# Graph attention in one block of a four-layer kernel: scores with the attending row on partitions, two exponentials instead of a piecewise linear step, probabilities turned on TensorE, batches unrolled

## The chip, the cores and the metric

One Trainium2 chip, one of its NeuronCores. The metric is the device time of one execution in microseconds, the median of three runs for the kernel before. All data are 32-bit floats.

## The reference, cut to what matters

Four graph layers run one after the other on x of 16 batches, 512 nodes, 128 features, each followed by a residual sum and a layer norm. The change touches the second layer alone:

```python
Wh = jnp.einsum('bnf,fo->bno', h, W)          # 16 x 512 x 128
a1, a2 = (a[:Fout, 0], a[Fout:, 0])
s1 = Wh @ a1
s2 = Wh @ a2
e = s1[:, :, None] + s2[:, None, :]           # 16 x 512 x 512
e = jnp.where(e >= 0, e, ALPHA * e)           # ALPHA = 0.2
e = jnp.where(adj_matrix[None] == 0, -jnp.inf, e)
attention = jax.nn.softmax(e, axis=-1)
h_prime = jnp.einsum('bij,bjo->bio', attention, Wh)
```

## The kernel before, in words

`program` runs its stages one after the other, each as a block in which every engine has its own instruction stream: load, the graph Laplacian and its eigenvectors (the long part, up to about 3611 us), with the diffusion layer inside it, then `attend` (the layer above), `filter_spectrum`, `edge_attend`. There is no planner: the order of each engine's work is the order of the code, and semaphores join them. P is 128, N is 512, C is 4 (chunks of 128 nodes), B is 16, F is 128.

`attend` starts with the layer norm of the stage before (DVE and ACT), then DVE prepares masks (`away`, L1324, and `awayT`, L1325: 0 where an edge is, -1e30 elsewhere) and the weights (L1328 to L1333). The 16 batches follow, the first, second and last two written out and the others in a hardware loop of two batches a turn (`batches`). For each batch:

- ACT copies x to `xs` (L1295), TensorE transposes it (L1256), ACT copies the result to `xT` (L1301), TensorE makes `Wh` with two more columns for s1 and s2 (L1261), a row of s2 spread over all partitions (L1263) and one of s1 (L1265); ACT copies `Wh` to `wh` (L1304).
- DVE finds the row maximum of s2 under the mask (L1351, four), adds s1 and applies the piecewise linear step to this maximum (L1354, L1355), and writes the maxima on diagonals (L1357), which TensorE spreads to a row (L1273). DVE then builds the scores with the *attended* node on the partitions (L1360, four), applies the piecewise linear step to them (L1365, four), finishes the batch before (L1339, L1343: divide by the sum and add to x), and subtracts the row of maxima (L1372, four).
- ACT takes the exponential (L1312, four). As the attended node is on the partitions, the result `pr` is at once the weight operand for TensorE's 16 matmuls (L1279, 32 records, as each such product is two), whose output holds the weighted sum and, by a column of ones, the sum of the probabilities.

In each engine's stream the projection of batch b + 1 stands ahead of the rest of batch b. Then comes the norm of the layer (L1173 to L1199), and the next stage.

Of the kernel before, what the change touches and what calls it, by code (L numbers as in the profile page):

```python
# [6 lines left out]
F32 = mybir.dt.float32  # L7
# [4 lines left out]
P = 128  # L12
N = 512
# [54 lines left out]
def sems(nc, ctx, names):  # L68
    return [ctx.enter_context(nc.semaphore(n)) for n in names.split()]
# [1134 lines left out]
def after(eng, sem, count):  # L1204

    if not isinstance(count, int) or count > 0:
        eng.wait_ge(sem, count)
# [13 lines left out]
def attend(nc, m):  # L1221

    with ExitStack() as ctx:
        (step, prep, prep_taken, prep2, ready, staged, xT_ready, xT_taken, proj_ready, proj_taken, m_ready, s1_used,
         mrow_ready, scores_ready, probs_ready, out_ready, out_taken, rec_ready) = sems(
            nc, ctx, "a_step a_prep a_prep_taken a_prep2 a_ready a_staged a_xT_ready a_xT_taken a_proj_ready "
                     "a_proj_taken a_m_ready a_s1_used a_mrow_ready a_scores_ready a_probs_ready a_out_ready a_out_taken a_rec_ready")
        sb = lambda n, *s: ctx.enter_context(nc.sbuf_tensor("a_" + n, [P, *s], F32))
        away, awayT = sb("away", C, N), sb("awayT", C, N)  # L1230
        WT, wcat, s1w, s2w = sb("WT", F), sb("wcat", F + 2), sb("s1w", P), sb("s2w", P)
        xs, xT = sb("xs", C, F), sb("xT", N)
        wh = sb("wh", 2, C, F + 3)
        s1, mx, mm, rec = sb("s1", C), sb("mx", C), sb("mm", C), sb("rec", C)
        diag, scr, sc = sb("diag", C, P), sb("scr", C, N), sb("sc", C, N)
        pr = sb("pr", C, N)
        tp = ctx.enter_context(nc.psum_tensor("a_tp", [P, C, P], F32))
        whp = ctx.enter_context(nc.psum_tensor("a_wh_ps", [P, C, 2 * P], F32))
        rows = ctx.enter_context(nc.psum_tensor("a_rows", [P, 3, N], F32))
        outp = ctx.enter_context(nc.psum_tensor("a_out", [P, C, 2 * P], F32))  # L1240
        norm = Norm(nc, ctx, m, "a_norm")
        block = ctx.enter_context(nc.Block())
        PER = 4

        @block.tensor
        def _(pe):
            nc.tensor.transpose(tp[:, 0, :], m.w["L1_gnn_W"][:], m.ident[:]).then_inc(prep, 1)
            pe.wait_ge(prep_taken, 1)
            for q in range(2):
                t = nc.tensor.matmul(whp[:, 0, q:q + 1], WT[:], m.w["L1_gnn_a"][:, q:q + 1], start=True, stop=True)  # L1250
            t.then_inc(prep2, 1)

            def project(b, u):
                pe.wait_ge(staged, b + 1)
                for c in range(C):
                    t = nc.tensor.transpose(tp[:, c, :], xs[:, c, :], m.ident[:])  # L1256
                t.then_inc(xT_ready, 1)
                pe.wait_ge(xT_taken, b + 1)
                after(pe, proj_taken, b)
                for c in range(C):  # L1260
                    nc.tensor.matmul(whp[:, c, 0:F + 2], xT[:, c * P:(c + 1) * P], wcat[:], start=True, stop=True)  # L1261
                after(pe, m_ready, b)
                nc.tensor.matmul(rows[:, 1, :], s2w[:], xT[:], start=True, stop=True)  # L1263
                after(pe, s1_used, b)
                nc.tensor.matmul(rows[:, 0, :], s1w[:], xT[:], start=True, stop=True).then_inc(proj_ready, 1)  # L1265

            def batch(b, u):
                if not isinstance(b, int) or b < B - 1:
                    project(b + 1, 1 - u)
                pe.wait_ge(m_ready, b + 1)  # L1270
                after(pe, scores_ready, b * C)
                for c in range(C):
                    t = nc.tensor.matmul(rows[:, 2, c * P:(c + 1) * P], m.ones[:], diag[:, c, :], start=True, stop=True)  # L1273
                t.then_inc(mrow_ready, 1)
                pe.wait_ge(probs_ready, (b + 1) * C)
                after(pe, out_taken, b)
                for r in range(C):
                    for c in range(C):
                        t = nc.tensor.matmul(outp[:, r, 0:F + 3], pr[:, c, r * P:(r + 1) * P], wh[:, u, c, :],  # L1279
                                             start=(c == 0), stop=(c == C - 1))  # L1280
                t.then_inc(out_ready, 1)

            pe.wait_ge(ready, 1)
            project(0, 0)
            batches(pe, batch, B - 1)

        @block.scalar
        def _(act):
            norm.scalar(act)
            act.wait_ge(ready, 1)  # L1290

            def stage(b, u):

                after(act, xT_ready, b)
                nc.scalar.activation(xs[:].rearrange("p c f -> p (c f)"), m.x[:, b].rearrange("p c f -> p (c f)")  # L1295
                                     if isinstance(b, int) else
                                     m.x[:, bass.ds(b, 1), :, :].rearrange("p o c f -> p (o c f)"), ACT.Copy).then_inc(staged, 1)

            def project(b, u):
                act.wait_ge(xT_ready, b + 1)  # L1300
                nc.scalar.activation(xT[:].rearrange("p (c n) -> p c n", c=C), tp[:], ACT.Copy).then_inc(xT_taken, 1)  # L1301
                act.wait_ge(proj_ready, b + 1)
                after(act, out_ready, b - 1)
                nc.scalar.activation(wh[:, u, :, 0:F + 2], whp[:, :, 0:F + 2], ACT.Copy).then_inc(proj_taken, 1)  # L1304

            def batch(b, u):
                if not isinstance(b, int) or b < B - 1:
                    stage(b + 1, 1 - u)
                    project(b + 1, 1 - u)
                for c in range(C):  # L1310
                    act.wait_ge(scores_ready, b * C + (c + 1))
                    nc.scalar.activation(pr[:, c, :], pr[:, c, :], ACT.Exp).then_inc(probs_ready, 1)  # L1312

            stage(0, 0)
            project(0, 0)
            batches(act, batch, B - 1)
            norm.scalar(act)

        @block.vector
        def _(dve):  # L1320
# [1 line left out]
            norm.vector(dve)  # L1322
            do = Steps(dve, step)
            v.tensor_scalar(away[:], m.adj[:], 0.0, -1e30, ALU.is_equal, ALU.mult)  # L1324
            v.tensor_scalar(awayT[:], m.adjT[:], 0.0, -1e30, ALU.is_equal, ALU.mult)  # L1325
            v.memset(wh[:, :, :, F + 2:F + 3], 1.0)
            dve.wait_ge(prep, 1)
            v.tensor_copy(wcat[:, 0:F], m.w["L1_gnn_W"][:])  # L1328
            v.tensor_copy(WT[:], tp[:, 0, :]).then_inc(prep_taken, 1)
            dve.wait_ge(prep2, 1)  # L1330
            do(v.tensor_copy(wcat[:, F:F + 2], whp[:, 0, 0:2]))
            v.tensor_scalar(s1w[:], m.ones[:], wcat[:, F:F + 1], None, ALU.mult)
            v.tensor_scalar(s2w[:], m.ones[:], wcat[:, F + 1:F + 2], None, ALU.mult).then_inc(ready, 1)  # L1333
            base = do.n

            def finish(b, u):

                dve.wait_ge(out_ready, b + 1)
                v.reciprocal(rec[:], outp[:, :, F + 2]).then_inc(rec_ready, 1)  # L1339
                dve.wait_ge(rec_ready, b + 1)  # L1340
                for c in range(C):
                    o = m.x[:, b, c, :] if isinstance(b, int) else m.x[:, bass.ds(b, 1), c, :].rearrange("p o f -> p (o f)")
                    t = v.scalar_tensor_tensor(o, outp[:, c, 0:F], rec[:, c:c + 1], o, ALU.mult, ALU.add)  # L1343
                t.then_inc(out_taken, 1)

            def batch(b, u):
                lp = Steps(dve, step, b * PER + base)
                dve.wait_ge(proj_taken, b + 1)
                v.tensor_copy(s1[:], wh[:, u, :, F])
                for c in range(C):  # L1350
                    t = v.tensor_tensor_reduce(scr[:, c, :], away[:, c, :], rows[:, 1, :], 1.0, -3e38, ALU.add, ALU.max,  # L1351
                                               mx[:, c:c + 1])
                lp(t)
                lp(v.tensor_tensor(mx[:], mx[:], s1[:], ALU.add))  # L1354
                lp(v.scalar_tensor_tensor(mm[:], mx[:], 0.2, mx[:], ALU.mult, ALU.max))  # L1355
                for c in range(C):
                    t = v.tensor_scalar(diag[:, c, :], m.ident[:], mm[:, c:c + 1], None, ALU.mult)  # L1357
                t.then_inc(m_ready, 1)
                for c in range(C):
                    t = v.scalar_tensor_tensor(sc[:, c, :], rows[:, 0, :], wh[:, u, c, F + 1:F + 2], awayT[:, c, :],  # L1360
                                               ALU.add, ALU.add)
                t.then_inc(s1_used, 1)
                dve.wait_ge(s1_used, b + 1)
                for c in range(C):
                    t = v.scalar_tensor_tensor(sc[:, c, :], sc[:, c, :], 0.2, sc[:, c, :], ALU.mult, ALU.max)  # L1365
                lp(t)
                assert lp.n == PER
                if not isinstance(b, int) or b > 0:
                    finish(b - 1, 1 - u)
                dve.wait_ge(mrow_ready, b + 1)  # L1370
                for c in range(C):
                    v.tensor_tensor(pr[:, c, :], sc[:, c, :], rows[:, 2, :], ALU.subtract).then_inc(scores_ready, 1)  # L1372

            batches(dve, batch, B - 1)
            finish(B - 1, (B - 1) % 2)
            dve.wait_ge(out_taken, B)
            norm.vector(dve)

# [433 lines left out]
```

## Time and profile before

| what | value |
|---|---|
| median of 3 runs | 4371.05 us (4370.43 to 4371.77) |
| the profiled execution's own time | 4372.59 us |
| its span, first to last instruction | 4369.5 us |
| VectorE (DVE) busy | 3368.4 us, 77% |
| TensorE (PE) busy | 2968.4 us, 68% |
| ScalarE (ACT) busy | 930.0 us, 21% |
| mean granted TensorE clock | 0.667 of full |

### The profile page before, as it was taken

All of it is one profiled execution on the core that took longest, in us unless ns stands there. A gap on an engine that the chain in (4) does not pass through costs nothing. (4 is left out here: it accounts for less than half of the span.)

```text
span 4369.5 us, 81639 instructions
## 1 busy us (share of the span) xinstructions
PE 2968.4 (68%) x21390; PEld 2151.6 (49%) x21390; DVE 3368.4 (77%) x19528; ACT 930.0 (21%) x3812; POOL 1213.4 (28%) x5213
## 2 busy tenths in 40 slices
PE   4787877777766665655346754668888864759694
PEld 3666666666655454444224432334444444647572
DVE  6888888888888888888687888889699738961553
ACT  1221222222233333333111110111111102321201
POOL 2545455555555555555200110000000000000000
PEclk6555555555555555555568877888999967879777
DMA  1000000000000000000110000000000000000001
GB/s 59 2 2 2 2 2 2 2 2 2 2 1 2 1 2 1 1 1 1 44 39 1 1 0 0 0 0 1 0 1 0 1 0 1 0 0 0 0 1 39
DMA packets 22431, 24.06 MB, mean 6 GB/s; under 512 B 2192, under 2 KB 20624, under 8 KB 21520
## 3 DMA queue, kind: packets, MB, share of 16 engines
q1 hardware_dynamic: 22032, 19.47, 1.4%
q8 instruction: 161, 2.64, 0.3%
q14 instruction: 238, 1.95, 0.1%
HBM read 15.28 MB, written 4.19 MB: 4 GB/s over the span
## 5 line engine op out<-in xcount | busy, mean ns | idle before, releaser
L302 PE MATMUL h_sums<-h_P,ones 128*128 128x60 f32 (+3 forms) x1020 | 315.3, 404 | 244.5 <-DVE h_P L488 165.9
L725 PE MATMUL d_acc<-d_h,U 128*128 128x512 f32 x1024 | 474.2, 607 | 0.0
L310 PE MATMUL h_axp<-h_XV,ident 128*128 128x64 f32 x1018 | 337.4, 435 | 182.9 <-POOL h_XV L354 182.9
L283 PE MATMUL h_sums<-h_parts,ones 128*128 128x19 f32 (+2 forms) x1020 | 315.3, 399 | 186.9 <-DVE h_parts L441 165.2
L787 POOL TENSOR_TENSOR m_c_mid<-m_c_m,m_halves 128x4 f32<-128x4 f32 x90 | 90.6, 1007 | 1217.6 <-DVE m_c_m L976 1217.6
L302 PEld LDWEIGHTS h_sums<-h_P,ones 128*128 128x128 f32 x1020 | 254.9, 310 | 305.2 <-issue 305.2
L291 PE MATMUL h_axp<-h_XV,x 128*128 128x4 bf16 x11514 | 388.5, 169 | 16.8 <-DVE h_CX L452 15.5
L283 PEld LDWEIGHTS h_sums<-h_parts,ones 128*128 128x128 f32 x1020 | 256.5, 312 | 272.7 <-DVE h_parts L441 232.9
L310 PEld LDWEIGHTS h_axp<-h_XV,ident 128*128 128x128 f32 x1018 | 254.7, 311 | 265.8 <-DVE h_y L526 216.8
L340 POOL TENSOR_TENSOR h_root<-urow,h_halves 128x1 f32<-128x1 f32 x510 | 277.1, 543 | 382.7 <-DVE urow L493 382.7
L291 PEld LDWEIGHTS h_axp<-h_XV,x 128*128 128x128 bf16 x11514 | 362.4, 105 | 34.0 <-DVE h_CX L452 24.9
L839 DVE RECIPROCAL m_work<-m_work 128x8 f32<-128x8 f32 (+8 forms) x99 | 296.2, 2992 | 3.4
L725 PEld LDWEIGHTS d_acc<-d_h,U 128*128 128x128 f32 x1024 | 190.5, 196 | 192.2 <-issue 192.2
L361 ACT ACTIVATE h_ntau<-h_EE 128x1 f32<-128x1 f32 x510 | 101.4, 199 | 845.5 <-DVE h_EE L524 836.3
L401 ACT ACTIVATE h_XV<-h_XV,urow 128x1 f32<-128x1 f32 x382 | 133.7, 381 | 566.0 <-DVE urow L506 566.0
L748 ACT ACTIVATE d_h<-d_acc 128x512 f32<-128x512 f32 x128 | 76.4, 597 | 585.6 <-PE d_acc L732 525.8
L493 DVE COPY urow<-h_sums 128x2 f32<-128x2 f32 x510 | 80.7, 158 | 124.7 <-PE h_sums L283 123.5
L1515 POOL COPY e_xs<-x 128x512 f32<-128x512 f32 x1 | 0.6, 610 | 632.9 <-POOLq L1382 632.9
L529 DVE SCALAR_TENSOR_TENSOR h_zp<-h_y,h_EE,below 128x4 f32<-128x4 f32 (+3 forms) x510 | 125.5, 246 | 53.2
L729 PEld LDWEIGHTS d_acc<-Wst,d_hT 128*128 128x128 f32 x1024 | 134.4, 192 | 61.2 <-issue 61.2
L330 POOL TENSOR_TENSOR h_XV<-h_XV 128x4 f32<-128x4 f32 (+3 forms) x510 | 100.1, 196 | 204.6 <-DVE h_XV L550 182.2
L354 POOL TENSOR_TENSOR h_XV<-h_sa,h_y 128x4 f32<-128x4 f32 (+3 forms) x510 | 99.7, 196 | 202.1 <-DVE h_y L526 202.1
(499 smaller groups left out, 7389.1 us busy)
## 6 DMA issues: line engine op xcount, KB each, us to landing
cut<-in_c_cut SPq DMA_DIRECT2D x1, 4608.0 KB, 13.7
x<-in_x SPq DMA_DIRECT2D x16, 256.0 KB, 5.3
out<-x SPq DMA_DIRECT2D x16, 256.0 KB, 3.7
adj<-in_adj SPq DMA_DIRECT2D x1, 1024.0 KB, 5.2
below<-in_c_below SPq DMA_DIRECT2D x1, 1024.0 KB, 7.6
neps<-in_c_neps SPq DMA_DIRECT2D x1, 1024.0 KB, 8.9
UT<-in_c_ramp SPq DMA_DIRECT2D x1, 1024.0 KB, 10.7
same<-in_c_same SPq DMA_DIRECT2D x1, 448.0 KB, 10.3
```

The source lines that it names most:

```text
L283: nc.tensor.matmul(PS1[:, lo:hi], m.ones[:], parts[:, lo:hi], start=True, stop=True).then_inc(sums_ready, 1)
L291: t = nc.tensor.matmul(AX4[:, r, :], part[:, c, r * P:(r + 1) * P], XVb[:, c, 2 * XS + 1::68], start=(c == c0 and i == 0), stop=(c == C - ...
L302: nc.tensor.matmul(PS2[:, :, T1 * c0:], m.ones[:], P2[:, :, c0:, :].rearrange("p i c t -> p i (c t)"), start=True, stop=True).then_inc(pv_ ...
L310: nc.tensor.matmul(sides(PSE), m.ident[:, r:r + 1].broadcast_to([P, P]), sides(XV[:, cr, 0:2 * RIGHT]), start=True, stop=True).then_inc(ro ...
L330: do(g.tensor_tensor(XV[:, c0:, RS], XV[:, c0:, XS], XVb[:, c0:, 2 * XS + 1], ALU.subtract))
L340: g.tensor_tensor(root[:], TT[:, k, 4:5], halves[:], ALU.pow).then_inc(root_done, 1)
L361: copy = lambda out, in_, **k: nc.scalar.activation(out, in_, ACT.Copy, **k)
L401: t = nc.scalar.activation(XV[:, c, vslot(k):vslot(k) + 1], XV[:, c, ES:ES + 1], ACT.Identity, scale=TT[:, k, 3:4], bias=XV[:, c, XS:XS + 1])
L529: zp_done = do.send(v.scalar_tensor_tensor(zp[:, c0:C], y[:, c0:C], EE[:, k, 3:4], column(m.below, k + 1)[:, c0:C], ALU.mult, ALU.mult))
L725: nc.tensor.matmul(self.acc[:], m.mixT[:, c, r * P:(r + 1) * P], src[:, :, c, :], start=(c == 0), stop=False, skip_group_check=True)
L729: nc.tensor.matmul(self.acc[:, j, :], self.hT[:, j, :], (m.Wst if t else m.fcT)[:], start=(t == 0 and j == 0), stop=False, skip_group_chec ...
L839: do(v.reciprocal(work[:, :, 0:W], work[:, :, 0:W]))
```

## The change

All in `attend`. The scores are built with the *attending* node on the partitions, where s1 and the maximum are values per partition. As exp grows with its argument and the step is the larger of e and 0.2 e, ACT takes exp(s2 + mask + s1 - m) and exp(0.2 (s2 + mask) + 0.2 s1 - m), and DVE keeps the larger of the two. The masked s2 row that the maximum instruction writes anyway is the input of both. The probabilities then have the wrong side on the partitions, so TensorE transposes them in four groups of four blocks (two PSUM buffers, `turn`), and ACT copies each group to `pT`.

Gone are `awayT`, `s1w`, the copy `xs`, the row of s1, the diagonals and their row, the score and step instructions on DVE and the subtraction. `wh` has three buffers, `sc`, `pr` and the new `shift` two. All 16 batches are written out, with a new order on every engine. Cut to its core:

```diff
 PE  def project(b):
-        pe.wait_ge(staged, b + 1)
+        after(pe, xT_taken, b)
         for c in range(C):
-            t = nc.tensor.transpose(tp[:, c, :], xs[:, c, :], m.ident[:])
+            t = nc.tensor.transpose(tp[:, c, :], m.x[:, b, c, :], m.ident[:])
         t.then_inc(xT_ready, 1)
         pe.wait_ge(xT_taken, b + 1)
         after(pe, proj_taken, b)
         for c in range(C):
             nc.tensor.matmul(whp[:, c, 0:F + 2], xT[:, c * P:(c + 1) * P], wcat[:], start=True, stop=True)
         after(pe, m_ready, b)
-        nc.tensor.matmul(rows[:, 1, :], s2w[:], xT[:], start=True, stop=True)
-        after(pe, s1_used, b)
-        nc.tensor.matmul(rows[:, 0, :], s1w[:], xT[:], start=True, stop=True).then_inc(proj_ready, 1)
+        nc.tensor.matmul(s2row[:], s2w[:], xT[:], start=True, stop=True).then_inc(proj_ready, 1)
+    def gather(b):
+        pe.wait_ge(probs_ready, (b + 1) * C)
+        for j in range(C):
+            after(pe, pT_taken, b * C + j - 1)
+            for r in range(C):
+                t = nc.tensor.transpose(turn[:, j % 2, r * P:(r + 1) * P], pr[:, b % 2, r, j * P:(j + 1) * P], m.ident[:])
+            t.then_inc(pT_ready, 1)
+        after(pe, out_taken, b)
+        pe.wait_ge(pT_taken, (b + 1) * C)
+        for r in range(C):
+            for c in range(C):
+                t = nc.tensor.matmul(outp[:, r, 0:F + 3], pT[:, c, r * P:(r + 1) * P], wh[:, b % BUF, c, :], ...)
+        t.then_inc(out_ready, 1)
+    for b in range(B):
+        if b + 1 < B: project(b + 1)
+        if b: gather(b - 1)
+    gather(B - 1)
 ACT
+    def turned(b):
+        for j in range(C):
+            act.wait_ge(pT_ready, b * C + j + 1)
+            if j == 0: after(act, out_ready, b)
+            nc.scalar.activation(pT[:, j, :], turn[:, j % 2, :], ACT.Copy).then_inc(pT_taken, 1)
+    def weigh(b):
+        act.wait_ge(m_ready, b + 1)
+        after(act, pT_ready, (b - 1) * C)
+        for c in range(C):
+            s = shift[:, b % 2]
+            nc.scalar.activation(pr[:, b % 2, c, :], sc[:, b % 2, c, :], ACT.Exp, bias=s[:, 0, c:c + 1])
+            nc.scalar.activation(sc[:, b % 2, c, :], sc[:, b % 2, c, :], ACT.Exp, scale=0.2,
+                                 bias=s[:, 1, c:c + 1]).then_inc(exp_ready, 1)
+    for b in range(B):
+        if b + 1 < B: project(b + 1)
+        if b: turned(b - 1)
+        weigh(b)
+    turned(B - 1)
 DVE
+    def score(b):
+        s1 = wh[:, b % BUF, :, F]
+        dve.wait_ge(proj_taken, b + 1)
+        for c in range(C):
+            t = v.tensor_tensor_reduce(sc[:, b % 2, c, :], away[:, c, :], s2row[:], 1.0, -3e38, ALU.add, ALU.max, mx[:, c:c + 1])
+        do(t)
+        do(v.tensor_tensor(mx[:], mx[:], s1, ALU.add))
+        do(v.scalar_tensor_tensor(mm[:], mx[:], 0.2, mx[:], ALU.mult, ALU.max))
+        v.tensor_tensor(shift[:, b % 2, 0, :], s1, mm[:], ALU.subtract)
+        v.scalar_tensor_tensor(shift[:, b % 2, 1, :], s1, 0.2, mm[:], ALU.mult, ALU.subtract).then_inc(m_ready, 1)
+    def larger(b):
+        for c in range(C):
+            dve.wait_ge(exp_ready, b * C + c + 1)
+            v.tensor_tensor(pr[:, b % 2, c, :], pr[:, b % 2, c, :], sc[:, b % 2, c, :], ALU.max).then_inc(probs_ready, 1)
+        dve.wait_ge(probs_ready, (b + 1) * C)
+    for b in range(B):
+        if b: larger(b - 1)
+        if b > 1: finish(b - 2)
+        score(b)
+    larger(B - 1)
+    finish(B - 2)
+    finish(B - 1)
```

`finish` does what it did. ACT's `project` keeps its two copies, the second of which now waits for the output of three batches earlier.

## Rows read from the trace of the kernel before

**Rows 1.** The stage by windows: us, busy us (instructions) by engine, PEclk is the granted clock

```profile
3649.00:3874.70 225.70, 155.28 (x880) 133.62 (x880) 201.90 (x513) 67.04 (x111) 0.00 (x0) 0.86 0.00 0
```

**Rows 2.** The stage's instruction groups: busy us, mean ns | idle before them and its releaser

```profile
L1360 DVE SCALAR_TENSOR_TENSOR a_sc<-a_rows,a_wh,a_awayT 128x512 f32<-128x512 f32 x64 | 43.5, 743 | 0.0
L1351 DVE CUSTOM_DVE_ANT_0 a_scr<-a_away,a_rows 128x512 f32<-128x512 f32 x64 | 40.1, 681 | 0.0
L1365 DVE SCALAR_TENSOR_TENSOR a_sc<-a_sc 128x512 f32<-128x512 f32 x64 | 39.9, 685 | 0.5
L1372 DVE TENSOR_TENSOR a_pr<-a_sc,a_rows 128x512 f32<-128x512 f32 x64 | 39.7, 682 | 11.7 <-PE a_rows L1273 11.7
L1312 ACT ACTIVATE a_pr<-a_pr 128x512 f32<-128x512 f32 x64 | 38.8, 629 | 24.6 <-DVE a_pr L1372 24.6
```

**Rows 3.** Timeline of one batch: start us, us, engine line operation [idle before, releaser]

```profile
3755.09 2.48 DVE L1372 TENSOR_TENSOR a_pr<-a_sc,a_rows 128x512 f32<-128x512 f32 x4 [0.69 <-PE a_rows L1273]
...
3757.56 0.68 DVE L1351 CUSTOM_DVE_ANT_0 a_scr<-a_away,a_rows 128x512 f32<-128x512 f32 x1
...
3758.29 5.52 PE L1279 MATMUL a_out<-a_wh,a_pr 128*128 128x131 f32 x32 [3.23 <-ACT a_pr L1312]
...
3760.51 0.88 DVE L1357 TENSOR_SCALAR a_diag<-ident,a_mm 128x128 f32<-128x128 f32 x4
...
3763.65 0.60 PE L1256 MATMUL a_tp<-ident,a_xs 128*128 128x128 f32 x4
...
3766.93 1.12 DVE L1343 SCALAR_TENSOR_TENSOR x<-a_out,a_rec,x 128x128 f32 x4 [0.17 <-DVE a_rec L1339]
...
3768.82 1.29 DVE L1372 TENSOR_TENSOR a_pr<-a_sc,a_rows 128x512 f32<-128x512 f32 x2 [0.76 <-PE a_rows L1273]
```

**Rows 4.** A copy without and with a bias per partition, and the start-to-start distance, ACT

```profile
3917.92 0.69 ACT L1445 ACTIVATE f_hid<-f_hid_ps,w_L_gnn_b 128x512 f32<-128x512 f32 x1 [4.54 <-PE f_hid_ps L1418]
3918.51 0.62 ACT L1435 ACTIVATE f_xs<-x 128x512 f32 x1
3919.03 0.59 ACT L1442 ACTIVATE f_agg<-f_agg_ps 128x512 f32<-128x512 f32 x1
```

**Rows 5.** The stage's start, from the masks to the first scores, in the timeline

```profile
3638.04 1.22 DVE L1325 TENSOR_SCALAR a_awayT<-adjT 128x2048 f32<-128x2048 f32 x1
...
3641.11 0.28 DVE L1333 TENSOR_SCALAR a_s2w<-ones,a_wcat 128x128 f32<-128x128 f32 x1
...
3642.20 1.09 PE L1256 MATMUL a_tp<-ident,a_xs 128*128 128x128 f32 x4 [1.52 <-ACT a_xs L1295]
...
3649.00 0.68 DVE L1351 CUSTOM_DVE_ANT_0 a_scr<-a_away,a_rows 128x512 f32<-128x512 f32 x1
...
3652.88 1.13 PE L1263 MATMUL a_rows<-a_xT,a_s2w 128*128 128x512 f32 x2 [0.91 <-DVE a_diag L1357]
...
3657.30 1.28 ACT L1312 ACT_TABLE_LOAD   x1
```

**Rows 6.** Granted clock, the last number but two, over one batch and around 16 transposes

```profile
3755.10:3758.30 3.20, 0.01 (x1) 0.01 (x1) 3.20 (x8) 2.48 (x5) 0.00 (x0) 1.00 0.00 0
...
3759.50:3762.90 3.40, 3.40 (x18) 3.40 (x17) 3.29 (x11) 0.00 (x0) 0.00 (x0) 0.50 0.00 0
3762.90:3769.70 6.80, 5.11 (x32) 3.73 (x31) 5.80 (x13) 1.36 (x3) 0.00 (x0) 1.00 0.00 0
...
3605.90:3609.30 3.40, 1.97 (x16) 1.73 (x16) 1.27 (x3) 0.00 (x0) 0.00 (x0) 1.00 0.00 0
3609.30:3612.70 3.40, 0.30 (x1) 0.14 (x1) 2.86 (x9) 0.00 (x0) 0.00 (x0) 1.00 0.01 2
```

**Rows 7.** 128x512 products of TensorE at half clock, in the timeline

```profile
3568.04 3.62 PE L1102 MATMUL b_ps<-b_z,b_vT 128*128 128x512 f32 x4
```

**Rows 8.** The stage's end: outputs of the last batch, and the norm, in the timeline

```profile
3866.79 6.45 PE L1279 MATMUL a_out<-a_wh,a_pr 128*128 128x131 f32 x32 [6.33 <-ACT a_pr L1312]
...
3874.66 12.47 DVE L1173 BATCH_NORM_STATS2 a_norm_stats<-x 128x6 f32<-128x128 f32 x64
```

More of the change, by code:

```diff
@@ L1221, in attend @@
 def attend(nc, m):
+    BUF = 3
     with ExitStack() as ctx:
[L1225 to L1228, printed above, removed]
+        (step, prep, prep_taken, ready, xT_ready, xT_taken, proj_ready, proj_taken, m_ready, exp_ready, probs_ready,
+         pT_ready, pT_taken, out_ready, out_taken, rec_ready) = sems(
+            nc, ctx, "a_step a_prep a_prep_taken a_ready a_xT_ready a_xT_taken a_proj_ready a_proj_taken a_m_ready a_exp_ready "
+                     "a_probs_ready a_pT_ready a_pT_taken a_out_ready a_out_taken a_rec_ready")
         sb = lambda n, *s: ctx.enter_context(nc.sbuf_tensor("a_" + n, [P, *s], F32))
[L1230 to L1236, printed above, removed]
+        away = sb("away", C, N)
+        WT, wcat, s2w = sb("WT", F), sb("wcat", F + 2), sb("s2w", P)
+        xT = sb("xT", N)
+        wh = sb("wh", BUF, C, F + 3)
+        mx, mm, rec = sb("mx", C), sb("mm", C), sb("rec", C)
+        shift = sb("shift", 2, 2, C)
+        sc, pr, pT = sb("sc", 2, C, N), sb("pr", 2, C, N), sb("pT", C, N)
         tp = ctx.enter_context(nc.psum_tensor("a_tp", [P, C, P], F32))
         whp = ctx.enter_context(nc.psum_tensor("a_wh_ps", [P, C, 2 * P], F32))
-        rows = ctx.enter_context(nc.psum_tensor("a_rows", [P, 3, N], F32))
+        s2row = ctx.enter_context(nc.psum_tensor("a_s2row", [P, N], F32))
+        turn = ctx.enter_context(nc.psum_tensor("a_turn", [P, 2, N], F32))
         outp = ctx.enter_context(nc.psum_tensor("a_out", [P, C, 2 * P], F32))
@@ L1242, in attend @@
         block = ctx.enter_context(nc.Block())
-        PER = 4
         @block.tensor
@@ L1250, in _, with project @@
                 t = nc.tensor.matmul(whp[:, 0, q:q + 1], WT[:], m.w["L1_gnn_a"][:, q:q + 1], start=True, stop=True)
-            t.then_inc(prep2, 1)
-            def project(b, u):
-                pe.wait_ge(staged, b + 1)
+            t.then_inc(prep, 1)
+            def project(b):
+                after(pe, xT_taken, b)
                 for c in range(C):
-                    t = nc.tensor.transpose(tp[:, c, :], xs[:, c, :], m.ident[:])
+                    t = nc.tensor.transpose(tp[:, c, :], m.x[:, b, c, :], m.ident[:])
                 t.then_inc(xT_ready, 1)
@@ L1262, in project @@
                 after(pe, m_ready, b)
-                nc.tensor.matmul(rows[:, 1, :], s2w[:], xT[:], start=True, stop=True)
-                after(pe, s1_used, b)
-                nc.tensor.matmul(rows[:, 0, :], s1w[:], xT[:], start=True, stop=True).then_inc(proj_ready, 1)
[L1267 to L1274, printed above, removed]
-                pe.wait_ge(probs_ready, (b + 1) * C)
+                nc.tensor.matmul(s2row[:], s2w[:], xT[:], start=True, stop=True).then_inc(proj_ready, 1)
+            def gather(b):
+                pe.wait_ge(probs_ready, (b + 1) * C)
+                for j in range(C):
[3 more added lines that the diff above has]
+                    t.then_inc(pT_ready, 1)
                 after(pe, out_taken, b)
+                pe.wait_ge(pT_taken, (b + 1) * C)
                 for r in range(C):
                     for c in range(C):
-                        t = nc.tensor.matmul(outp[:, r, 0:F + 3], pr[:, c, r * P:(r + 1) * P], wh[:, u, c, :],
+                        t = nc.tensor.matmul(outp[:, r, 0:F + 3], pT[:, c, r * P:(r + 1) * P], wh[:, b % BUF, c, :],
                                              start=(c == 0), stop=(c == C - 1))
@@ L1283, in _ @@
             pe.wait_ge(ready, 1)
-            project(0, 0)
-            batches(pe, batch, B - 1)
+            project(0)
+            for b in range(B):
+                if b + 1 < B:
+                    project(b + 1)
+                if b:
+                    gather(b - 1)
+            gather(B - 1)
         @block.scalar
@@ L1289, in _, with project @@
             norm.scalar(act)
[L1290 to L1299, printed above, removed]
+            def project(b):
@@ L1300, in project @@
                 act.wait_ge(xT_ready, b + 1)
+                after(act, proj_ready, b)
                 nc.scalar.activation(xT[:].rearrange("p (c n) -> p c n", c=C), tp[:], ACT.Copy).then_inc(xT_taken, 1)
                 act.wait_ge(proj_ready, b + 1)
[L1303 to L1309, printed above, removed]
-                for c in range(C):
-                    act.wait_ge(scores_ready, b * C + (c + 1))
-                    nc.scalar.activation(pr[:, c, :], pr[:, c, :], ACT.Exp).then_inc(probs_ready, 1)
@@ L1314, in _ @@
-            stage(0, 0)
-            project(0, 0)
-            batches(act, batch, B - 1)
+                after(act, out_ready, b - BUF + 1)
+                nc.scalar.activation(wh[:, b % BUF, :, 0:F + 2], whp[:, :, 0:F + 2], ACT.Copy).then_inc(proj_taken, 1)
+            def turned(b):
+                for j in range(C):
+                    act.wait_ge(pT_ready, b * C + j + 1)
+                    if j == 0:
+                        after(act, out_ready, b)
+                    nc.scalar.activation(pT[:, j, :], turn[:, j % 2, :], ACT.Copy).then_inc(pT_taken, 1)
@@ L1317, in _ @@
+            act.wait_ge(ready, 1)
+            project(0)
+            for b in range(B):
+                if b + 1 < B:
+                    project(b + 1)
+                if b:
+                    turned(b - 1)
+                weigh(b)
+            turned(B - 1)
             norm.scalar(act)
@@ L1324, in _ @@
             v.tensor_scalar(away[:], m.adj[:], 0.0, -1e30, ALU.is_equal, ALU.mult)
-            v.tensor_scalar(awayT[:], m.adjT[:], 0.0, -1e30, ALU.is_equal, ALU.mult)
             v.memset(wh[:, :, :, F + 2:F + 3], 1.0)
@@ L1329, in _, with finish @@
             v.tensor_copy(WT[:], tp[:, 0, :]).then_inc(prep_taken, 1)
-            dve.wait_ge(prep2, 1)
+            dve.wait_ge(prep, 2)
             do(v.tensor_copy(wcat[:, F:F + 2], whp[:, 0, 0:2]))
-            v.tensor_scalar(s1w[:], m.ones[:], wcat[:, F:F + 1], None, ALU.mult)
             v.tensor_scalar(s2w[:], m.ones[:], wcat[:, F + 1:F + 2], None, ALU.mult).then_inc(ready, 1)
-            base = do.n
-            def finish(b, u):
+            def score(b):
+                s1 = wh[:, b % BUF, :, F]
+                dve.wait_ge(proj_taken, b + 1)
+                for c in range(C):
+                    t = v.tensor_tensor_reduce(sc[:, b % 2, c, :], away[:, c, :], s2row[:], 1.0, -3e38, ALU.add, ALU.max,
+                                               mx[:, c:c + 1])
+                do(t)
[8 more added lines that the diff above has]
+                dve.wait_ge(probs_ready, (b + 1) * C)
+            def finish(b):
                 dve.wait_ge(out_ready, b + 1)
@@ L1341, in finish @@
                 for c in range(C):
-                    o = m.x[:, b, c, :] if isinstance(b, int) else m.x[:, bass.ds(b, 1), c, :].rearrange("p o f -> p (o f)")
+                    o = m.x[:, b, c, :]
                     t = v.scalar_tensor_tensor(o, outp[:, c, 0:F], rec[:, c:c + 1], o, ALU.mult, ALU.add)
                 t.then_inc(out_taken, 1)
[L1346 to L1376, printed above, removed]
+                dve.wait_ge(out_taken, b + 1)
+            for b in range(B):
+                if b:
+                    larger(b - 1)
+                if b > 1:
+                    finish(b - 2)
+                score(b)
+            larger(B - 1)
+            finish(B - 2)
+            finish(B - 1)
             norm.vector(dve)
```

## The prediction

> **What bounds the kernel now.** The busy shares of the whole span say little, so I read the stage alone. From the first maximum to the following norm it takes 225.7 us, of which DVE is busy 201.9, TensorE 155.3 and ACT 67.0 [rows 1]. DVE is the bound. The group list says with what: four kinds of 128x512 instruction, 64 of each, at 681 to 743 ns [rows 2], and the only waits worth a look are 11.7 us of DVE for the row of maxima. The timeline of one batch shows the beat: the first subtraction of a batch starts at 3755.09, that of the next at 3768.82, so a batch takes 13.7 us [rows 3], and 16 make the stage. ACT and TensorE fill gaps beside it.
>
> **The change, engine by engine.** DVE loses the scores (L1360), the step (L1365), the subtraction (L1372), the diagonals (L1357) and the copy of s1, and gains four maxima of two tiles in SBUF, which I price as L1372, 0.69 us, and two small ones. Its work per batch falls to four instructions like L1372 and four like L1351, 0.68 each [rows 2], and some 1.8 of small ones and the finish: about 7 us. ACT loses the copy of x and four exponentials and gains eight exponentials and four copies. TensorE loses the s1 row and the eight records of L1273, and gains 16 transposes. By busy time the largest engine would have 9 us a batch, and the stage would shrink by a third. But the order of the new loops has to be followed, because each engine's stream is in order.
>
> In the new order DVE does larger(b-1), finish(b-2), score(b). larger(b-1) waits for the last pair of exponentials of batch b-1, and score(b) is queued behind it, although it needs nothing of it. ACT's exponentials of batch b wait for score(b). TensorE's s2 row of batch b+1 waits for score(b) too, since there is one PSUM buffer for it, and both ACT's copy of `wh` (b+1) and the transposes of the probabilities (b-1) stand behind that row; the exponentials of b stand behind those copies on ACT. So there is one ring through all three engines, with no overlap of the long parts. Its length, with TensorE at full clock:
>
> 1. Eight exponentials. A copy of 128x512 takes 0.59 us, one with a bias per partition 0.69; starts are about 0.10 closer than durations (0.69 gives 0.59, 0.62 gives 0.52) [rows 4]. The exponential without bias takes 0.629 [rows 2]. So 0.73 with one, started every 0.62 to 0.63: 7 x 0.62 + 0.73 = **5.07**. Nearest rows from both sides: 0.52 (no cost of the bias) and 0.69 (no overlap).
> 2. DVE: the last maximum 0.69 and two hand-overs, **0.76** (its row is L1372's [rows 2]; the other three lie beside the exponentials).
> 3. finish(b-2): four corrections 1.12 [rows 3] and the reciprocal with its hand-over, an estimated 0.26, **1.38**. The outputs it needs started with the exponentials and take 5.5 us [rows 3], so they are there at 5.6 against 5.83: just hidden.
> 4. score(b): from the first maximum, 3757.56, to the first diagonal, 3760.51, it is 2.95 [rows 3]; two small instructions instead of the diagonals, **3.19**.
> 5. TensorE's s2 row: 1.13 when it starts from a stall [rows 5], with two hand-overs **1.22**. The transposes of x and `Wh` for b+1 lie ahead of it, beside the DVE part, and cost nothing: some 2.5 us of work in the 4.6 us from step 3 on; without that cover they would add these 2.5.
> 6. ACT: `wh` copy 0.52, then four copies of turned blocks. The third waits until the first has freed its buffer (0.60) and four transposes have run (0.60 to 0.66 [rows 3]); from there each takes 0.52. **2.91** to the next exponential.
>
> Sum 14.53, say 14.5: longer than 13.7 now, though every engine has less than 10 us of work.
>
> **TensorE's clock** is the second term. After the idle stretch from 3755.10 to 3758.30 the clock is at 0.50 (1.2 GHz) from 3759.50 to 3762.90, then at 1.00 (2.4 GHz) again [rows 6]. The fall came 4.4 us after the engine went idle, and now it hits the output products, which DVE does not wait for. In the new ring the engine finishes the outputs about 5.7 us after the exponentials begin, has only some 1.7 us of work until the s2 row at 10.4, and a fall 4.4 us later is at about 10.1: over the s2 row and the transposes, which are on the ring. Prices at half clock: four 128x512 records take 3.62 [rows 7], 0.84 each without a tail of 0.25, against 0.44 in the 1.13 of the two at full [rows 5], so the row costs 0.8 more. Four transposes take 1.09 [rows 5], 0.85 without the tail, so that the four groups and not the copies set step 6: 0.04 + 4 x 0.85 + 0.52 = 3.96 instead of 2.91. Together 1.85, a ring of 16.4. As the ring is not tied to the clock's changes, I take four batches in five at half: 14.5 + 0.8 x 1.85 = **16.0**.
>
> The 16 transposes of L1107 filled the stretch 3605.90 to 3609.30, 1.97 us busy, and the clock stayed at 1.00 in the next stretch, with 0.30 us of work in it [rows 6]; here transposes held the clock up. The Trainium skill, page "TensorE: Matmul & The Clock Gate", section "Part 4: PE-mode transpose", says the opposite, that transposes do not count as busy time for the clock. That rule speaks against this change: it would keep the clock low into the outputs. This trace disagrees with it, and what such a fall would cost is the third rival below.
>
> **Start and end.** Ahead of the first maximum go `awayT` (1.22, 1.15 without overlap), one weight fill (0.28, 0.2), the copy of x (0.62 and a hand-over) and the s1 row (about 0.9) [rows 4, 5]: 2.9 less, so it starts at 3646.1 instead of 3649.00. Then score 3.19, s2 row 1.22, `wh` copy 0.52, the table load, hidden now but here in line ahead of the first exponential, 1.28 [rows 5], exponentials 5.07, maximum 0.76, score 3.19, s2 row 1.22, copies 2.91: batch 1 begins its exponentials at 3665.5. Thirteen rings of 16.0 put batch 14 at 3873.5. The last score has no projection behind it: 5.07 + 0.76 + 1.38 + 3.19 = 10.4, so 3883.9. Then 5.83, the turning 4.3 at half clock, the outputs 6.45 [rows 8], finish 1.4: 3901.9, where the norm now begins at 3874.66 [rows 8]. **27.3 us longer.** Writing the loop out I cost at nothing: the beat of 13.7 shows no turn of the loop, and the code moves no DMA; TensorE's and DVE's idle time would cover a late fetch.
>
> The profiled execution took 4372.59 us, its span 4369.5; the median of the runs is 1.5 below the profiled one, and a difference in the span carries over: 4371.05 + 27 = **4398 us**. A measurement of this kernel can tell about 0.2%, 8.7 us, from no change.
>
> **Rivals.**
>
> - *The clock holds.* Rings of 14.5, turning and outputs at full at the end: 3665.5 + 188.5 + 10.4 + 5.8 + 3.2 + 5.6 + 1.4 = 3880.4, 5.7 longer, **4377**, within 0.2%. For it: transposes held the clock [rows 6], and the work per batch is about today's. Against: nearly all of TensorE's work now stands in one part of the ring.
> - *Faster: the bias is free.* Place: the eight exponentials, step 1. If they start every 0.50 us, as no copy with a bias does, and the clock holds, the 16 batches are 16 x 8 x 0.12 = 15.4 shorter than in the first rival: 9.7 less than now, **4361**. It decides at about 0.51 each with a full clock. Against: [rows 4].
> - *The outputs come late.* The 5.52 us of outputs have 3.40 at half [rows 6]; all at full they would be about 3.8, all at half 7.4. Then finish waits until 7.5 instead of 5.83, 1.7 more a batch, rings of 18: 13 x 2 more, **4424**. By the skill's rule on transposes this would be the time.
> - *It overlaps as named.* If three `wh` buffers and double `sc` and `pr` did let score(b) run beside exponentials of b-1, the ring would be near TensorE's 9.5 us and the stage 60 us shorter. The order of DVE's stream excludes it; I give it no chance of its own.
>
> **How the numbers follow.** Forecast 0.69, clock holds 0.14, outputs late 0.12, faster 0.05. The forecast's own range is 4386 to 4412: all rings at half give 32 more, the bias between its bounds -5 to +8. To hold 8 in 10 the range takes in the first rival: 4375 to 4412. Slower by over 0.2%: 0.69 + 0.12 = 0.81; within: 0.14; faster: 0.05.
>
> **What would show it.** Right: in the stage of the changed kernel DVE and ACT each have long idle times, DVE's before the maxima, released by ACT, ACT's before the `wh` copy, released by the s2 row, and before the first exponential none; starts of score(b) 16 us apart (even steps of 14.5 and 16.4); the clock at 0.50 during most s2 rows and transposes. Wrong: a beat below 14; scores of b beside the exponentials of b-1; DVE or ACT without idle time; a wait of the reciprocal for the outputs of over 1 us (the third rival).

## The result and the profile after

The changed kernel takes **4400.47 us** (median of 4 runs, 4398.35 to 4401.43), the kernel before 4370.74 beside it (4 runs): ratio 1.0067, 95% interval 1.005 to 1.0085. It is slower by 29.7 us. The profiled execution took 4401.08 us with a span of 4399.2, 29.7 more than the span before. The page of the changed kernel, span and busy times:

```profile
span 4399.2 us, 81574 instructions
## 1 busy us (share of the span) xinstructions
PE 2981.4 (68%) x21486; PEld 2152.7 (49%) x21486; DVE 3281.1 (75%) x19350; ACT 997.3 (23%) x3924; POOL 1213.1 (28%) x5213
```

The busy times mislead: DVE has 87 us less work (3368.4 to 3281.1), ACT 67 and TensorE 13 more, and yet the time grew. The stage by itself, from its first maximum to the norm, in windows (columns as in [rows 1]), and three windows inside one batch, for the clock below:

```profile
3645.80:3904.30 258.50, 168.14 (x975) 133.20 (x974) 114.61 (x337) 135.04 (x224) 0.00 (x0) 0.82 0.00 1
...
3791.50:3793.60 2.10, 2.10 (x4) 0.96 (x5) 0.00 (x0) 0.00 (x1) 0.00 (x0) 0.50 0.00 0
3793.60:3797.10 3.50, 3.02 (x16) 2.40 (x14) 0.00 (x0) 2.72 (x5) 0.00 (x0) 0.67 0.00 0
3797.40:3801.20 3.80, 3.79 (x34) 3.80 (x35) 1.62 (x3) 3.80 (x7) 0.00 (x0) 1.00 0.00 0
```

It takes 258.5 us where it took 225.7 [rows 1], 32.8 more; it begins 3.2 earlier, and that makes the 29.6. Of these 3.2 us the change made 2.5: from the start of the norm ahead of the stage to the first maximum it is 34.8 us instead of 37.4. The other 0.6 lie ahead of that norm, in code that the change does not touch. DVE works 114.6 of its 258.5 us, ACT 135.0, TensorE 168.1. No engine is busy enough to be the bound. The group list of the stage says what each waits for:

```profile
L1314 ACT ACTIVATE a_pr<-a_sc,a_shift 128x512 f32<-128x512 f32 x64 | 45.5, 710 | 1.5 <-DVE a_shift L1353 1.4
L1315 ACT ACTIVATE a_sc<-a_sc,a_shift 128x512 f32<-128x512 f32 x64 | 45.3, 708 | 0.0
L1358 DVE TENSOR_TENSOR a_pr<-a_pr,a_sc 128x512 f32<-128x512 f32 x64 | 44.3, 692 | 133.6 <-ACT a_sc L1315 133.6
L1347 DVE CUSTOM_DVE_ANT_0 a_sc<-a_away,a_s2row 128x512 f32<-128x512 f32 x64 | 40.2, 683 | 6.9 <-ACT a_wh L1300 6.4
...
L1264 PE MATMUL a_s2row<-a_xT,a_s2w 128*128 128x512 f32 x31 | 32.1, 1135 | 50.6 <-DVE a_shift L1353 50.6
...
L1300 ACT ACTIVATE a_wh<-a_wh_ps 128x520 f32<-128x520 f32 x16 | 9.7, 604 | 105.2 <-PE a_s2row L1264 105.2
```

DVE sits idle 133.6 us for the exponentials, ACT 105.2 us for the s2 row (ahead of its copy of `wh`), TensorE 50.6 us for DVE's maxima (ahead of that s2 row): three waits in a circle. The timeline of one ring, from the first exponential of one batch (3781.12) to that of the next (3797.15), shows it link by link:

```profile
3781.12 0.71 ACT L1314 ACTIVATE a_pr<-a_sc,a_shift 128x512 f32<-128x512 f32 x1
...
3781.36 3.84 PE L1277 MATMUL a_out<-a_wh,a_pT 128*128 128x131 f32 x32 [0.78 <-ACT a_pT L1307]
...
3785.40 0.71 ACT L1315 ACTIVATE a_sc<-a_sc,a_shift 128x512 f32<-128x512 f32 x1
...
3786.14 0.69 DVE L1358 TENSOR_TENSOR a_pr<-a_pr,a_sc 128x512 f32<-128x512 f32 x1 [0.53 <-ACT a_sc L1315]
...
3786.87 0.18 DVE L1363 RECIPROCAL a_rec<-a_out 128x4 f32<-128x4 f32 x1
3787.08 1.13 DVE L1367 SCALAR_TENSOR_TENSOR x<-a_out,a_rec,x 128x128 f32<-128x128 f32 x4
3788.24 0.69 DVE L1347 CUSTOM_DVE_ANT_0 a_sc<-a_away,a_s2row 128x512 f32<-128x512 f32 x1
...
3791.28 0.15 DVE L1353 SCALAR_TENSOR_TENSOR a_shift<-a_wh,a_mm 128x4 f32<-128x4 f32 x1
...
3791.49 2.07 PE L1264 MATMUL a_s2row<-a_xT,a_s2w 128*128 128x512 f32 x2 [3.69 <-DVE a_shift L1353]
...
3793.36 3.26 PE L1271 MATMUL a_turn<-ident,a_pr 128*128 128x128 f32 x16
...
3793.60 0.60 ACT L1300 ACTIVATE a_wh<-a_wh_ps 128x520 f32<-128x520 f32 x1 [7.01 <-PE a_s2row L1264]
...
3797.15 0.72 ACT L1314 ACTIVATE a_pr<-a_sc,a_shift 128x512 f32<-128x512 f32 x1
```

Exponentials to 3786.11, the last maximum to 3786.83, finish, maxima from 3788.24, shifts to 3791.43, s2 row to 3793.56, `wh` copy at 3793.60, exponentials again at 3797.15. None of these steps runs beside another. The three small windows above are of this ring: the granted clock is 0.50 in the s2 row, 0.67 in the mean over the transposes and 1.00 in the outputs, which take 3.84 us here and 5.52 before [rows 3]. In the kernel before the half clock fell on part of the outputs, and the projection had the full clock [rows 6].

### The profile page after: what moved, and what is told of

It is laid out like the page before. It is cut to its first block and busy times, and to the rows that moved or that the text cites. A ratio compares the mean times of both kernels' runs of the same rounds, so it can differ in the third digit from the quotient of the medians.

```text
span 4399.2 us, 81574 instructions
## 1 busy us (share of the span) xinstructions
PE 2981.4 (68%) x21486; PEld 2152.7 (49%) x21486; DVE 3281.1 (75%) x19350; ACT 997.3 (23%) x3924; POOL 1213.1 (28%) x5213
## 5 line engine op out<-in xcount | busy, mean ns | idle before, releaser
L787 POOL TENSOR_TENSOR m_c_mid<-m_c_m,m_halves 128x4 f32<-128x4 f32 x90 | 90.6, 1007 | 1217.1 <-DVE m_c_m L976 1217.1
## 6 DMA issues: line engine op xcount, KB each, us to landing
cut<-in_c_cut SPq DMA_DIRECT2D x1, 4608.0 KB, 13.7
same<-in_c_same SPq DMA_DIRECT2D x1, 448.0 KB, 10.1
```

## The experiments

Theory: the order of the three streams makes one ring, and its s2 row and transposes meet the clock's fall. Rivals: the clock is not on the path; the work added is what costs; transposes do not hold the clock up. Results are given with the kernel before run beside them. Its median differs between sets of runs (4368.17, 4370.29 and 4371.01 us), so experiments of different sets are compared by their ratios to it.

**1. Hold the clock.**

```diff
             for c in range(C):
                 nc.tensor.matmul(whp[:, c, 0:F + 2], xT[:, c * P:(c + 1) * P], wcat[:], start=True, stop=True)
+            for _ in range(3 if b else 0):
+                nc.tensor.matmul(tp[:].rearrange("p c n -> p (c n)"), m.ident[:], xT[:], start=True, stop=True)
             after(pe, m_ready, b)
```

> The changed kernel with three more 128x512 products, whose result nobody reads, on TensorE ahead of every s2 row but the first, in the time in which it waits for DVE's maxima. Nothing else is touched. Theory (a ring through the three engines, with the s2 row and the transposes at half clock): the light stretch of TensorE is gone, the clock stays at 1.00, the starts of the exponentials of two batches are 14.5 us apart instead of 15.7 to 16.5, and 13 rings of 1.7 less make about 4378 us. The transposes and the row show 0.43 us per 512 columns. Rival (the clock is not on the path, or the added work delays the s2 row): 4400 us or more, beat 16.2.

4374.98 us against 4368.17 before: ratio 1.0017 (1.0007 to 1.0026). With more work the kernel is 0.5% faster than without (1.0017 against 1.0067, about 22 us). A window of one ring, 3708.3 to 3722.6:

```profile
3708.30:3722.60 14.30, 11.15 (x68) 8.09 (x68) 7.16 (x21) 7.98 (x15) 0.00 (x0) 1.00 0.00 1
```

Clock 1.00, and the exponentials of two batches start 14.36 us apart in all of the steady rings. The fall of the clock costs the changed kernel 22 us, and the ring at full clock is still longer than 13.7. That does not split the 29.7 us into 22 and 8, because the kernel before loses time to the clock as well: experiment 8 takes 10.9 us off it in the same way. With the clock held in both (1.0017 here, 0.9975 there) the changed kernel is about 18 us slower. So the ring's length makes about 18 of the 29.7 us, and the clock's greater cost the other 11.

**2. One knot: score(b) first on DVE.**

```diff
             for b in range(B):
+                score(b)
                 if b:
                     larger(b - 1)
                 if b > 1:
                     finish(b - 2)
-                score(b)
```

> The changed kernel with one edit on DVE: score(b) is issued ahead of larger(b-1) and finish(b-2) instead of behind them. The instructions are the same ones. Theory (ring made by the order of DVE's stream): score(b) runs beside the exponentials of b-1, so the ring loses score and finish and has instead the copy of xT, the Wh products and the s2 row behind the exponentials: 5.0 + 0.6 + 1.9 + 0.5 + 2.4 = 10.5 us at full clock, and about 4323 us in all. Rival (the stage is long because of the work added, not of its order): 4400 us, beat 16.

4315.68 us against 4368.17, ratio 0.9878 (0.9862 to 0.9895). The same instructions, 83 us less than the changed kernel (0.9878 against 1.0067), and 52 less than the kernel before. Its timeline:

```profile
3694.18 0.71 ACT L1314 ACTIVATE a_pr<-a_sc,a_shift 128x512 f32<-128x512 f32 x1
...
3695.14 0.15 DVE L1353 SCALAR_TENSOR_TENSOR a_shift<-a_wh,a_mm 128x4 f32<-128x4 f32 x1
...
3699.08 0.57 ACT L1297 ACTIVATE a_xT<-a_tp 128x512 f32<-128x512 f32 x1
...
3699.71 1.16 PE L1262 MATMUL a_wh_ps<-a_wcat,a_xT 128*128 128x130 f32 x8 [1.01 <-ACT a_xT L1297]
...
3700.71 1.02 PE L1264 MATMUL a_s2row<-a_xT,a_s2w 128*128 128x512 f32 x2
...
3701.77 0.60 ACT L1300 ACTIVATE a_wh<-a_wh_ps 128x520 f32<-128x520 f32 x1 [2.11 <-PE a_s2row L1264]
...
3704.59 0.71 ACT L1314 ACTIVATE a_pr<-a_sc,a_shift 128x512 f32<-128x512 f32 x1
```

The score of the next batch ends (L1353, 3695.14) when the exponentials have hardly begun (3694.18), and the s2 row, at full clock, waits for nothing but its input. The ring is 10.41 us: exponentials, copy of xT, products, s2 row, copies.

**3. The other knot: transposes ahead of the s2 row.**

```diff
 PE
-                after(pe, m_ready, b)
-                nc.tensor.matmul(s2row[:], s2w[:], xT[:], start=True, stop=True).then_inc(proj_ready, 1)
+            def spread(b):
+                after(pe, m_ready, b)
+                nc.tensor.matmul(s2row[:], s2w[:], xT[:], start=True, stop=True).then_inc(proj_ready, 1)
...
                 if b:
                     gather(b - 1)
+                if b + 1 < B:
+                    spread(b + 1)
 ACT (take is project's second copy, of wh)
                 weigh(b)
+                if b + 1 < B:
+                    take(b + 1)
```

> The changed kernel with DVE's order as it is, but the s2 row of b+1 issued on TensorE behind transposes and outputs of b-1 instead of ahead of them, and ACT's copy of wh of b+1 behind the exponentials of b. Theory (second knot of the ring, the turning queued behind the s2 row): transposes and copies of b-1 run beside finish and score, and the ring is exponentials 5.0, maximum 0.8, finish 1.4, score 3.2: 10.3 us, about 4318 us in all. Rival (the DVE order alone makes the ring, the place of the s2 row is of no matter): 4400 us, beat 16.

4315.4 us, ratio 0.988 (0.9863 to 0.9896). Its timeline:

```profile
3697.46 0.72 ACT L1321 ACTIVATE a_pr<-a_sc,a_shift 128x512 f32<-128x512 f32 x1 [0.27 <-DVE a_shift L1363]
...
3703.45 1.13 DVE L1377 SCALAR_TENSOR_TENSOR x<-a_out,a_rec,x 128x128 f32<-128x128 f32 x4
...
3704.49 1.04 PE L1273 MATMUL a_turn<-ident,a_pr 128*128 128x128 f32 x8
...
3707.83 0.72 ACT L1321 ACTIVATE a_pr<-a_sc,a_shift 128x512 f32<-128x512 f32 x1 [0.27 <-DVE a_shift L1363]
```

The transposes (L1273) run beside DVE's finish and score, the first exponential waits for the shifts alone, and the ring is 10.37 us. Either knot alone held the stage; undoing either gives the same time, by two different rings.

**4. The price of the bias.** `bias=s[:, 0, c:c + 1]` and `bias=s[:, 1, c:c + 1]` are left out.

> The changed kernel with both exponentials without their bias per partition (the shift by s1 and the maximum is left out of the computation). Theory (ACT's eight exponentials lie on the ring at 0.61 us each, 0.09 of it the bias): starts 0.53 apart, the ring 0.7 shorter, 15 to 16 times: about 4390 us. Rival (ACT off the path): 4400 us.

4384.87 us, ratio 1.0038 (1.0023 to 1.0052), some 13 us below the changed kernel (1.0038 against 1.0067):

```profile
3709.72 0.62 ACT L1314 ACTIVATE a_pr<-a_sc 128x512 f32<-128x512 f32 x1
...
3710.24 0.62 ACT L1315 ACTIVATE a_sc<-a_sc 128x512 f32<-128x512 f32 x1
...
3725.34 0.62 ACT L1314 ACTIVATE a_pr<-a_sc 128x512 f32<-128x512 f32 x1
```

Exponentials start 0.52 apart instead of 0.61, and the rings are 15.1 and 15.6 us in turn. ACT's exponentials are on the ring. The price per instruction, 0.09, is as forecast: the eight take 4.26 us instead of 4.99. The mean ring is 0.88 shorter (15.33 instead of 16.21), so 0.73 of it are the exponentials; the other 0.15 come from step 6, which meets the half clock less.

**5. Written out, nothing else.** The kernel before with `batches` in the stage replaced by `for b in range(last + 1): batch(b, b % 2)`.

> The kernel before with one part of the change alone: its 16 batches of the stage written out, nothing else. Theory (writing out costs and gains nothing, the beat of 13.7 us showed no turn of the loop): within 2 us of the kernel before. Rival (the loop's turn cost time, or the longer code is late at an engine): 5 us or more either way.

4370.7 against 4370.29 us, ratio 1.0002 (0.9992 to 1.0011): nothing. In its trace every steady batch takes 13.65 us; with the loop every second one takes 13.73, half a microsecond in all.

**6. Both knots.** Built on experiment 3; `turned`, `larger` and `finish` are unchanged inside.

```diff
 PE
+                if b: turns(b - 1)             # gather's transposes
                 if b + 1 < B: spread(b + 1)
+                if b: gather(b - 1)            # gather's products
 ACT
+                weigh(b, [0])
                 if b: turned(b - 1)
-                weigh(b)
                 if b + 1 < B: take(b + 1)
+                weigh(b, [1, 2, 3])
 DVE
-                if b: larger(b - 1)
-                if b > 1: finish(b - 2)
-                score(b)
+                if b: larger(b - 1, [0])
+                score(b)
+                if b: larger(b - 1, [1, 2, 3])
+                if b > 1: finish(b - 2)
```

> The changed kernel with the knots of the ring undone together. DVE: first maximum pair of b-1, score(b), the other three, finish. TensorE: transposes of b-1, s2 row of b+1, outputs of b-1. ACT: the first pair of exponentials of b, the four turned copies of b-1, wh of b+1, the other three pairs. Same instructions, same buffers. Theory (no engine has over 9 us of work a batch once the order lets them run together): a beat of 9.2 us, about 73 us less than the kernel before, about 4295 us. Rival (one knot is all there is, as the two runs with one edit each gave the same time): 4315 us, beat 10.4.

4296.79 us against 4370.29, ratio 0.9836 (0.982 to 0.9853): the best of all, 1.6% below the kernel before. The beat is 9.18 us. The stage in its windows (3646 to 3804) and its waits from 3680 to 3780, eleven batches:

```profile
3646.00:3804.00 158.00, 131.67 (x966) 110.97 (x966) 111.32 (x346) 130.76 (x222) 0.00 (x0) 0.98 0.00 1
```

```profile
DVE a_sc L1364 <- ACT a_wh L1312: 22.9, 11, 2.1
...
ACT a_pT L1319 <- PE a_turn L1273: 8.1, 22, 0.5
...
ACT a_wh L1312 <- PE a_s2row L1266: 2.9, 11, 0.3
```

ACT works 131 of 158 us and TensorE 132; ACT's waits of 8.1 and 2.9 us in eleven batches are 1 us in 9.18. Now an engine's work is close to the bound.

**7. Transposes as the filling.** As experiment 1, with `for k in range(24 if b else 0): nc.tensor.transpose(tp[:, k % C, :], xT[:, k % C * P:(k % C + 1) * P], m.ident[:])`.

> As the run that fills TensorE's light stretch, but with 24 transposes of 128x128 that nobody reads, instead of three 128x512 products (24 x 0.11 us, the same 2.6 us of work). Theory (transposes hold the clock as products do, as in the trace of before): clock 1.00, beat 14.5, 4375 us. Rival (the Trainium skill, page TensorE: Matmul & The Clock Gate, Part 4, that transposes do not count as busy time): the clock falls as before, beat about 16.2 and more where the transposes run at half clock and delay the s2 row, 4395 us or more.

4378.5 against 4370.29 us, ratio 1.0019 (1.0009 to 1.0029). Two rings of it:

```profile
3698.50:3712.80 14.30, 11.21 (x86) 9.68 (x86) 7.16 (x21) 7.98 (x15) 0.00 (x0) 1.00 0.00 1
3712.80:3727.20 14.40, 11.20 (x86) 9.68 (x86) 7.16 (x21) 8.08 (x16) 0.00 (x0) 1.00 0.00 1
```

Clock 1.00, steady rings of 14.36 us, as with products. The 24 transposes held the clock as the three products did. The Trainium skill, page "TensorE: Matmul & The Clock Gate", section "Part 4: PE-mode transpose", says that they do not count as busy time for the clock; the measurement decides, and here they do.

**8. The same filling in the kernel before.**

```diff
                 t.then_inc(mrow_ready, 1)
+                for _ in range(3):
+                    nc.tensor.matmul(tp[:].rearrange("p c n -> p (c n)"), m.ident[:], xT[:], start=True, stop=True)
                 pe.wait_ge(probs_ready, (b + 1) * C)
```

> The kernel before with three more 128x512 products, whose result nobody reads, on TensorE behind the row of maxima, in its idle 3.2 us ahead of the outputs: the filling that took 22 us off the changed kernel. Theory (there the clock's fall hits only the outputs, which DVE does not wait for): the clock stays at 1.00, the outputs take 3.8 us instead of 5.5, the beat stays 13.7, within 3 us of the kernel before. Rival (the half clock costs this kernel too, through the s2 and s1 rows or the projection): 5 us or more faster.

4360.08 against 4371.01 us, ratio 0.9975 (0.9965 to 0.9986): 10.9 us faster. The theory missed here, the rival was right.

```profile
L1281 PE MATMUL a_out<-a_wh,a_pr 128*128 128x131 f32 x512 | 64.3, 284 | 26.9 <-ACT a_pr L1314 26.9
...
L1374 DVE TENSOR_TENSOR a_pr<-a_sc,a_rows 128x512 f32<-128x512 f32 x64 | 39.5, 681 | 1.2 <-PE a_rows L1273 1.2
```

Before, the outputs were:

```profile
L1279 PE MATMUL a_out<-a_wh,a_pr 128*128 128x131 f32 x512 | 90.6, 357 | 55.3 <-ACT a_pr L1312 55.3
```

The outputs take 64.3 us busy in all instead of 90.6, and the wait of the subtraction for the row of maxima falls from 11.7 us [rows 2] to 1.2, which is nearly all of the gain. The steady beat is 12.87 us instead of 13.69 in the mean. DVE does not wait for the outputs, but the projection of the next batch and the row of maxima stand behind them on TensorE.

**9. Experiment 6 again.**

> The kernel with the knots undone together, a second time beside the kernel before on another day's chip: beat 9.2 us and 72 to 75 us less than the kernel before, as in its first run. Rival (that gain was of one chip): less than 65 or over 80.

4302.75 against 4371.01 us, ratio 0.9841 (0.9825 to 0.9857), 68.3 us less, below the 72 expected and above the 65 of the rival; the interval agrees with the first. Its beat is 9.18 again, and the stage takes 157.1 us as against 157.3, but the first exponential starts at 3653.7 instead of 3646.1. The profiled runs of the two are 7.7 us apart, and 7.6 of them lie ahead of the stage, in code that no experiment touched. Both are recorded for the same chip, a quarter of an hour apart, so whether the gain depends on the chip is not tested.

## Why the prediction was right

The sign, the cause and the size held: 4398 forecast, 4400.5 measured, in the range 4375 to 4412, with the forecast's case and not one of its rivals. That the number is within 2.5 us is in part luck, as the misses below have opposite signs. By its steps:

| step | forecast | measured |
|---|---|---|
| 1 exponentials | 5.07 | 4.99 to 5.00 |
| 2 last maximum | 0.76 | 0.76 |
| 3 finish | 1.38 | 1.38 |
| 4 score | 3.19 | 3.19 |
| 5 s2 row at half clock | 1.22 + 0.8 | 2.16 to 2.17, in every batch |
| 6 copies and transposes | 2.91, at half 3.96 | 3.26 to 4.01 |
| ring | 14.5, half 16.4, taken 16.0 | 15.74 to 16.50, mean 16.21 |
| first maximum | 3646.1 | 3645.83 |
| batch 1 begins its exponentials | 3665.5 | 3667.72 |
| batch 14 | 3873.5 | 3878.49 |
| norm begins | 3901.9 | 3904.28 |

- **The ring** was shown, not only argued: each of its two knots was undone alone (experiments 2 and 3) and took the whole excess and more. Step 3's condition held too: the reciprocal starts at 3786.87 straight behind the maximum, without a wait. It was not "just hidden" but by 1.7 us: the outputs ran at full clock and end 4.1 us after the first exponential, not 5.6.
- **The clock** was a guess in its share: four batches in five at half. The s2 row was at half in all of them and the transposes in part, so the mean ring was 0.2 longer than taken, 2.8 us in thirteen. The clock fell 7.9 to 10.2 us after the first exponential, always ahead of the s2 row at 10.4; the forecast had about 10.1. Its distance of 4.4 us from the engine's last work, taken from one batch of the kernel before, is no constant: from the end of the outputs it is 3.9 to 6.1 us here, with 1.8 us of work in between. The s2 rows of batches 1 and 2, ahead of these rings, were at half as well (2.03 and 2.07 us instead of 1.13), most of the 2.2 us at batch 1. Against that, the last outputs ran at full clock, 3.84 us instead of 6.45, 2.6 less. Together these leave the 2.4 us by which the norm begins late.
- **The price of the half clock**: with the clock held (experiment 1) rings are 14.36 us, 0.15 under the forecast, as step 6 took 2.82. A ring with the clock at half for nearly all of step 6, 16.50, costs 2.14 more, not 1.85, for the two records of the s2 row cost 0.94 and step 6 costs 1.19 (forecast 0.8 and 1.05). The mean ring costs 1.85 more, where the forecast had 0.8 x 1.85 = 1.48: 0.37 too little for the clock beside 0.14 too much for the ring itself.
- **The first maximum** came at 3645.83 against 3646.1, but the change brought it forward by 2.5 us and not 2.9; the 0.6 from ahead of the stage hid that.
- **Writing out** costs nothing (experiment 5), as taken. The first rival (the clock holds) has its time in experiment 1, 6.8 us above the kernel before against the 5.7 given for it; what failed in it is its condition. Its sum has 5.6 us for the last outputs at full clock, which take 3.84; a longer start made up for it. The second, a free bias, has 13 us in experiment 4 with the real clock, still slower than before.
- **The range**: its lower end of 4386 is not worked out. The bound of 0.52 per exponential would take 7 x 0.10 = 0.7 us off a batch, about 10 in all, not the 5 named.
- **The third rival** rested on the page's rule on transposes. Experiment 7 contradicts the rule, and the outputs of the changed kernel are never late. Its price for outputs all at half, 7.4 us, should have been twice the 3.8 at full, 7.6.
- **What was wrong** stands in a half sentence on the kernel before, that its fall of the clock "hits the output products, which DVE does not wait for". Experiment 8 shows that it cost 10.9 us there, through the row of maxima, whose 11.7 us of wait had been read and put aside. The forecast of this change did not use it, so it did no harm; but a part of what the change set out to remove was to be had with three products.
- The "overlap as named" was given no chance, rightly; yet its estimate, a stage 60 us shorter, came near what the order of experiment 6 gave: a stage 68 us shorter (157.3 us against 225.7).

## What to carry to other kernels

Before adding up busy times, write each engine's stream in its order and follow the waits round once: here work for under 10 us a batch made a ring of 14.4 at full clock, because an instruction that was ready stood behind one that was not, on DVE and on TensorE alike. Extra buffers give no overlap if the order of the stream doesn't use them; moving one call was worth 83 us. When two kernels are compared, ask what the clock costs each of them, not only the slower one. When TensorE is idle for some microseconds within each batch, ask which instructions will meet the lower clock, follow what is queued behind them, and try filling the gap with work nobody reads.

## What the runs showed of the hardware that was not expected

- Work that nobody reads made two kernels faster: the changed one by about 22 us, as its forecast said, the kernel before by 10.9, against its forecast. In both the steady batches then have TensorE's clock at 1.00.
- Transposes keep the clock up as products do: 24 transposes and three 128x512 products in the same place both gave rings of 14.36 us.
- Undoing a knot also cured the clock. In experiment 2 the s2 row takes 1.02 us without a wait, the steady rings are at clock 1.00, and the stage needs no filling.
- The stretches at half clock drift against the batches: rings of 15.74, 16.04, 16.47 and 16.50 us follow each other in turn, all through step 6, while steps 1 to 5 don't differ by more than 0.02 us.
